# A graph kernel's first layer: messages sent in four parts, each part's sums made while the next part is sent

### What is the reference?

```python
def layer0(x, edge_index, Wn_w, Wn_b, Wg_w, Wg_b, Wa_w, Wa_b):
    row, col = (edge_index[0], edge_index[1])       # src, dst
    x_col = x[col]
    alpha = jax.nn.sigmoid(x_col @ Wa_w + Wa_b)
    neigh = x_col * alpha
    aggr = jax.ops.segment_sum(neigh, row, num_segments=x.shape[0])
    return jnp.tanh(x @ Wn_w + Wn_b + (aggr @ Wg_w + Wg_b))

h = jnp.maximum(_layernorm(x), 0.0)
x = x + layer0(h, jnp.stack([src, dst]), ...)
h = jnp.maximum(_layernorm(x), 0.0)
x = x + layer1(h, ...)   # edge softmax per dst, weighted sum of h[src], plus h @ loop_weight
```

### Which lines change?

The items are cut into four parts of 104 groups, each part with buckets of its own in the table (1248 pairs in all, 888 before). From the second part on, every group also carries a sum group of three pairs of the part before: SyncE reads the pairs back (`fetch`), ScalarE makes their six one-hots, each as Abs of the distance and then one Relu over all six (`choose`), TensorE sums (`sum_up`), VectorE adds (`add`). The last part's 108 sum groups run behind the messages, where VectorE makes three of the six one-hots. SyncE clears the ends of the next part's buckets during a part. The separate sums stage is gone. `sum_rows` is allocated from the beginning and lends its space to earlier stages; it is set to zero at the start of the second part.

The core of the diff (left out: the bucket tables made once per part, the buffers, and the code of `stage_sums0`, which is taken away):

```diff
-SEEN = (ITEMS - TILES + 1) * P
-PG = 4
-PGROUPS = -(-((SEEN + TILES * (ALIGN - 1)) // ALIGN) // PG // 2) * 2
-PAIRS = PGROUPS * PG
-SURE = SEEN // ALIGN
-SPOTS = PAIRS * ALIGN
+PARTS = 4
+SPAN = ITEMS // PARTS
+PG = 3
+PAIRS = SPAN // W * PG
+assert PAIRS >= (SPAN * P + TILES * (ALIGN - 1)) // ALIGN
+SPOTS = PARTS * PAIRS * ALIGN
+FILLS = 7
+PB = -(-PAIRS // P)
...
+            for n in range(PARTS):
+                link_up(dve.tensor_scalar(k.begin[:, n], need[:, n], float(ALIGN), float(n * PAIRS * ALIGN), ALU.mult, ALU.add))
+            link_up(dve.tensor_tensor(k.fill_at[:].rearrange("a (r t) -> a r t", r=PARTS), k.begin[0:1], total[0:1, :, 0:TILES], ALU.add))
...
+            def bring(i, r):
+                g, s = RING * i + r, r % 2
+                wait(sp, members, g - 1)
+                wait(sp, picks, g - 1)
+                sp.dma_start(wide[:, s], group(dsts, g).partition_broadcast(P)).then_inc(wide_in[s], 16)
+                sp.dma_start(high[:, s], group(highs, g).partition_broadcast(STACK)).then_inc(wide_in[s], 16)
+
+            def fetch(i, r):
+                h = RING * i + r
+                at = load_numbers(nc, mybir.EngineType.SP, row_of[:, pairs(h)], SPOTS)
+                wait(sp, totals, PG * (h - RING + 1))
+                for q in range(PG):
+                    sp.dma_start(back[:, r, q], k.table_d[bass.ds(at[q], ALIGN), :].rearrange("(p j) d -> p (j d)", j=2)
+                                 ).then_inc(back_in[r], 16)
+
+            def clear(i, n):
+                at = load_numbers(nc, mybir.EngineType.SP, k.fill_at[0:1, bass.ds((i - PER * n) * FILLS + TILES * (n + 1), FILLS)],
+                                  SPOTS - ALIGN)
+                for q in range(FILLS):
+                    sp.dma_start(k.table_d[bass.ds(at[q], ALIGN), :].rearrange("(p j) d -> p (j d)", j=2), k.zero[:]
+                                 ).then_inc(filled, 16)
+
+            def step(i, n, clears, sums):
                 for r in range(RING):
-                    g, s = RING * i + r, r % 2
-                    wait(sp, members, g - 1)
-                    wait(sp, picks, g - 1)
-                    sp.dma_start(wide[:, s], group(dsts, g).partition_broadcast(P)).then_inc(wide_in[s], 16)
-                    sp.dma_start(high[:, s], group(highs, g).partition_broadcast(STACK)).then_inc(wide_in[s], 16)
-            repeat(sp, STEPS, step)
+                    bring(i, r)
+                    if sums:
+                        fetch(i - LAG, r)
+                if clears:
+                    clear(i, n)
+
...
+            for n in range(PARTS):
+                first, more = PER * n, n < PARTS - 1
+                step(first, n, more, n >= 2)
+                if n >= 1:
+                    all_landed(n)
+                    step(first + 1, n, more, True)
+                if more:
+                    run(first + 1 + (n >= 1), first + CLEARS, n, True, n >= 1)
+                    run(first + CLEARS, first + PER, n, False, n >= 1)
+                else:
+                    run(first + 2, first + PER, n, False, True)
+
+            def late(i):
+                for r in range(RING):
+                    fetch(i, r)
+            late(LATE)
+            all_landed(PARTS)
+            with sp.Fori(LATE + 1, SUMS) as i:
+                late(i)
...
+            def begin(n):
+                wait(dve, based, RING * PER * n + n)
+                dve.tensor_copy(k.base[:, 0], k.begin[:, n]).then_inc(based, 1)
+
+            def choose(i, r):
+                h = RING * i + r
+                dve.wait_ge(back_in[r], 16 * PG * (i + 1))
+                wait(dve, totals, PG * (h - 1))
+                dve.tensor_tensor(match[:, r % 2, 0:MINE], bc(chunks[:, r, 0:MINE, D].unsqueeze(2), [P, MINE, P]),
+                                  bc(k.iota[:].unsqueeze(1), [P, MINE, P]), ALU.is_equal).then_inc(extras, 1)
+
+            def add(h, s):
+                tiles = load_numbers(nc, mybir.EngineType.DVE, tile_of[:, pairs(h)], TILES - 1)
+                dve.wait_ge(totals, PG * (h + 1))
+                for q in range(PG):
+                    wait(dve, added, PG * h + q)
+                    mine = k.rows[:, bass.ds(tiles[q], 1), :].squeeze(1)
+                    dve.tensor_tensor(mine, mine, total[:, s, q], ALU.add).then_inc(added, 1)
+
+            def step(i, n, sums):
                 for r in range(RING):
                     g = RING * i + r
                     matrices(g, r % 2, RING // 2 * i + r // 2)
+                    h = RING * (i - LAG) + r
+                    if sums and not (isinstance(h, int) and h == 0):
+                        add(h - 1, (r - 1) % 2)
                     if not (isinstance(g, int) and g == 0):
                         results(g - 1, (r - 1) % RING, i if r else i - 1)
-                    move_on(g, r % 2)
-            repeat(dve, STEPS, step)
-            results(LAST, LAST % RING, STEPS - 1)
+                    move_on(g, r % 2, n)
+
+            for n in range(PARTS):
+                if n == 1:
+                    dve.memset(k.rows[:], 0.0).then_inc(emptied, 1)
+                    dve.wait_ge(emptied, 1)
+                begin(n)
+                step(PER * n, n, n >= 2)
+                if n == 1:
+                    step(PER * n + 1, n, True)
+                with dve.Fori(PER * n + 1 + (n == 1), PER * (n + 1)) as i:
+                    step(i, n, n >= 1)
+            results(GS - 1, RING - 1, STEPS - 1)
...
+            with dve.Fori(LATE, SUMS) as i:
+                for r in range(RING):
+                    choose(i, r)
+                    add(RING * i + r - 1, (r - 1) % 2)
+            add(RING * SUMS - 1, 1)
...
+            def sum_up(i, r):
+                h = RING * i + r
+                pe.wait_ge(matches, h + 1)
+                wait(pe, added, PG * (h - 1))
+                for q in range(PG):
+                    for j in range(2):
+                        mm = pe.matmul(total[:, r % 2, q], match[:, r % 2, 2 * q + j], chunks[:, r, 2 * q + j, 0:D],
+                                       start=(j == 0), stop=(j == 1))
+                    mm.then_inc(totals, 1)
+
+            def step(i, n, sums):
                 for r in range(RING):
                     g = RING * i + r
-                    count(g, r % 2)
+                    count(g, r % 2, n)
                     product(g, r % 2)
                     kinds(g, r % 2)
                     before(g, r % 2)
-            repeat(pe, STEPS, step)
+                    if sums:
+                        sum_up(i - LAG, r)
+
+            for n in range(PARTS):
+                step(PER * n, n, n >= 2)
+                if n == 1:
+                    step(PER * n + 1, n, True)
+                with pe.Fori(PER * n + 1 + (n == 1), PER * (n + 1)) as i:
+                    step(i, n, n >= 1)
+            with pe.Fori(LATE, SUMS) as i:
+                for r in range(RING):
+                    pe.wait_ge(extras, RING * (i - LATE) + r + 1)
+                    sum_up(i, r)
 
...
+            def send(i, r):
+                g = RING * i + r
+                wait(act, landed[r], 16 * W * i)
+                act.wait_ge(summed, g + 1)
+                act.copy(rows[:, r, :, 0:D], ps_rows[:, r % 2])
+                act.copy(rows[:, r, :, D], k.src_low[:, items(g)]).then_inc(rowed, 1)
+
+            def choose(i, r, a):
+                h = RING * i + r
+                act.wait_ge(back_in[r], 16 * PG * (i + 1))
+                wait(act, totals, PG * (h - 1))
+                for n in range(a, 2 * PG):
+                    op = act.activation(match[:, r % 2, n], k.iota[:], ACT.Abs, scale=-1.0, bias=chunks[:, r, n, D:D + 1])
+                op.then_inc(distances, 1)
+                act.wait_ge(distances, h + 1)
+                act.activation(match[:, r % 2, a:2 * PG], match[:, r % 2, a:2 * PG], ACT.Relu, scale=-1.0,
+                               bias=k.ones[:, 0:1]).then_inc(matches, 1)
+
+            def step(i, sums):
                 for r in range(RING):
-                    g = RING * i + r
-                    wait(act, landed[r], 16 * W * i)
-                    act.wait_ge(summed, g + 1)
-                    act.copy(rows[:, r, :, 0:D], ps_rows[:, r % 2])
-                    act.copy(rows[:, r, :, D], k.src_low[:, items(g)]).then_inc(rowed, 1)
-            repeat(act, STEPS, step)
+                    send(i, r)
+                    if sums:
+                        choose(i - LAG, r, 0)
+
+            for n in range(PARTS):
+                step(PER * n, n >= 2)
+                if n == 1:
+                    step(PER * n + 1, True)
+                with act.Fori(PER * n + 1 + (n == 1), PER * (n + 1)) as i:
+                    step(i, n >= 1)
+            with act.Fori(LATE, SUMS) as i:
+                for r in range(RING):
+                    choose(i, r, MINE)
...
-            repeat(pool, STEPS, step)
+            for n in range(PARTS):
+                wait(pool, filled, 16 * TILES * n)
```

(162 more changed lines are left out.)

106 lines of the change are left out of this document (46 added, 60 removed).

### What does the profiler show before the change?

The page is one execution under the profiler, slowest core; times in us unless marked ns, Lnnn a source line. Parts: engine busy times, 40 slices in busy tenths (PEclk is TensorE's granted clock), DMA queues, the critical chain, the costliest instruction groups (busy, mean ns, idle before and its releaser), DMA issues. The chain is left out here.

```text
span 5663.4 us, 106183 instructions
## 1 busy us (share of the span) xinstructions
PE 3783.0 (67%) x22212; PEld 2780.1 (49%) x22317; DVE 3384.2 (60%) x9585; ACT 2003.3 (35%) x5010; POOL 3340.3 (59%) x3384
## 2 busy tenths in 40 slices
PE   1366667766666766656777655777777777777774
PEld 1254545555455555545666643444444444444443
DVE  3665555555555555557888666555555555555555
ACT  0111111111111111110000115777777777777774
POOL 1047777777777777770000007777777777777771
PEclk9588787777877788878999865555555555555555
DMA  6643333333333333325767553333333333333334
GB/s 201 136 104 87 89 90 87 89 89 89 90 89 89 88 89 89 89 80 166 194 194 194 147 133 73 79 79 79 75 78 77 77 74 77 77 76 75 78 77 107
DMA packets 493615, 573.57 MB, mean 101 GB/s; under 512 B 88101, under 2 KB 427213, under 8 KB 493204
## 3 DMA queue, kind: packets, MB, share of 16 engines
q1 hardware_dynamic: 308411, 309.61, 21.7%
q0 software_dynamic: 107328, 215.37, 14.7%
q10 hardware_dynamic: 77593, 46.15, 3.1%
HBM read 412.04 MB, written 171.56 MB: 103 GB/s over the span
## 5 line engine op out<-in xcount | busy, mean ns | idle before, releaser
L985 POOL DMA_INDIRECT message_rows<-m_rows,m_place x1664 | 1691.2, 1016 | 538.3 <-issue 468.0
L1458 POOL DMA_INDIRECT g_rows<-h_rows,g_place x1664 | 1607.3, 966 | 558.8 <-issue 420.7
L1627 PE MATMUL g_ps<-g_rows,g_member 128*128 128x129 f32 x3328 | 1200.4, 495 | 433.5 <-DVE acc L1559 257.1
L1627 PEld LDWEIGHTS g_ps<-g_rows,g_member 128*128 128x128 f32 x3328 | 832.6, 311 | 725.5 <-issue 335.9
L972 ACT COPY m_rows<-m_ps_rows 128x512 f32<-128x512 f32 x416 | 243.9, 586 | 1910.2 <-DMA message_rows<-m_rows,m_place 1882.6
L1697 ACT ACTIVATE g_member<-g_away,g_weight,g_minus 128x128 f32<-128x128 f32 x1664 | 820.0, 493 | 61.0 <-ACT g_away L1692 0.8
L1559 DVE SCALAR_TENSOR_TENSOR acc<-acc,g_shrink,g_ps 128x129 f32 x1664 | 576.5, 346 | 374.6 <-DVE acc L1559 191.3
L946 PE MATMUL m_ps_rows<-node_rows,m_member 128*128 x3328 | 635.0, 350 | 133.8 <-issue 132.8
L1692 ACT ACTIVATE g_away<-iota,dst_cols 128x128 f32<-128x128 f32 x1664 | 644.8, 387 | 0.0
L946 PEld LDWEIGHTS m_ps_rows<-node_rows,m_member 128*128 128x128 f32 x3328 | 544.9, 248 | 185.0 <-issue 184.9
L1057 PE MATMUL a_ps<-a_rows,a_pick 128*128 128x128 f32 x3552 | 456.0, 281 | 200.8 <-DVE a_pick L1031 200.8
(11 more groups left out here) (267 smaller groups left out, 4563.1 us busy)
## 6 DMA issues: line engine op xcount, KB each, us to landing
a_rows<-message_rows SPq DMA_DIRECT2D x222, 516.0 KB, 3.7
m_wide<-item_dst SPq DMA_DIRECT2D x416, 128.0 KB
g_wide<-item_dst SPq DMA_DIRECT2D x104, 512.0 KB
m_high<-item_high SPq DMA_DIRECT2D x416, 87.0 KB
message_rows<-m_rows,m_place POOLq DMA_INDIRECT x1664
g_rows<-h_rows,g_place POOLq DMA_INDIRECT x1664
message_rows<-zero ACTq DMA_DIRECT2D x1, 13674.0 KB, 59.1
message_rows<-zero SPq DMA_DIRECT2D x98, 129.0 KB, 5.4
```

What stands on the lines that cost most here:

```text
L985: pool.indirect_dma_start(k.table_d[:], bass.IndirectOffsetOnAxis(place[:, r, t:t + 1], 0), rows[:, r, t, :], None, bounds_check=SPOTS - 1 ...
L1458: pool.indirect_dma_start(rows[:, r, j, 1:D + 2], None, k.h1_d[:], bass.IndirectOffsetOnAxis(place[:, r, j:j + 1], 0)).then_inc(row_in[r], 16)
L1627: pe.matmul(ps[:, j % BANKS, 0:D + 1], member[:, j % SLOTS], rows[:, r, j, 0:D + 1], start=True, stop=True).then_inc(summed, 1)
```

### How long did it take before?

| | before |
|---|---|
| median of three runs | 5668.92 us (5668.04 to 5672.49) |
| profiled execution, its time and its span | 5665.13 us, 5663.4 us |
| busy in the span: PE, DVE, ACT, POOL | 67%, 60%, 35%, 59% |
| message stores start, first to last | 352.4 to 2549.9 us |
| sums stage: first load of the table, last add | 2561.5 us, 3182.9 us |
| 1000 to 2000 us: granted PE clock, DMA share | 0.79, 0.33 |
| 2750 to 3150 us (sums): granted PE clock, DMA share | 1.00, 0.70 |
| 3200 to 5600 us (attention): granted PE clock, DMA share | 0.52, 0.33 |

### Did it help?

The kernel now needs 2.6% more time.

| | before | after |
|---|---|---|
| median | 5670.70 us (5668.04 to 5675.52) | 5814.58 us (5812.28 to 5822.57) |
| ratio to before | 1 | 1.0255, 95% interval 1.0237 to 1.0273 |
| profiled execution, its time and its span | 5665.13 us, 5663.4 us | 5822.57 us, 5820.8 us |
| message stores start, first to last | 352.4 to 2549.9 us | 352.5 to 3026.0 us |
| last sum added | 3182.9 us | 3299.3 us |

The change makes the kernel 2.55% slower. Cut at the last message store and at the last add, the difference of the two spans (157.4 us) is: stores 2197.5 us before and 2673.5 after, +476.0; from the last store to the last add 633.0 and 273.3, -359.7; from the last add to the end 2480.5 and 2521.5, +41.0. Up to the first store both take the same, 352.4 and 352.5 us.

A forecast was written before the change was run, and what follows sets the result against it. The prediction took a closed TensorE-ScalarE cycle to bound the overlapped groups, with GpSimd waiting. 5669 - 622 (old sums stage) + 227 (tail) + 1123 (longer groups) + 25 (tables, boundaries, clear) = 6422 us; predicted 6420, range 6120 to 6730.

The forecast's parts named there:

- closed ring: Overlapped groups: product, copy, one-hots, sum, count and next product follow in one closed cycle, 8.9 us against GpSimd's 5.28.
- The direction and the mechanism of the forecast: Whole kernel: slower, chance 0.93, because no send can start in overlapped groups until the preceding sum is through.
- the length of the ring: Overlapped groups: 8.3 us a cycle plus 0.6 for slower matmuls, 8.9 us; 3.6 us over the stores' pace, 1123 us.
- TensorE's part: Overlapped groups: six pair matmuls 1.54, count 0.41, issue 0.32 and product 1.51, together 3.78 us.
- ScalarE's part: Overlapped groups: copies 0.59 + 0.20, six Abs at 0.387 and a Relu at 0.87, together 3.98 us.
- The handovers: Overlapped groups: handovers in the cycle add about 0.5 us, bringing it to 8.3 us.
- a lower clock: Overlapped groups: TensorE waits more, so slower matmuls add 0.6 us to each cycle.
- The sums behind the messages: Tail after the message stores: the last part's 108 sum groups at 2.1 us each, 227 us.
- Taking away the old stage: Sums stage behind the messages: its 622 us, 2.8 us per four pairs, go away.
- The other side of the forecast: Overlapped groups: the cycle does not bind, GpSimd still paces at 5.28 us, about 5300 us; faster at all 0.06.
- these 25 us: Message stage: larger bucket tables, part boundaries and the mid-stage clear of the sums, about 25 us.

### Why the kernel is slower, and where the forecast went wrong

**The main cause is a closed ring between TensorE and ScalarE, made by the order of the programs and not by the amount of work.** In every overlapped group ScalarE copies a product and then makes the one-hots of a sum; TensorE makes that sum right behind the product and may start the next product only then. Product, copy, one-hots, sum and next product thus follow each other in one line, 6.31 us a turn at full clock and 6.82 on average, where GpSimd's stores alone need 5.28. When TensorE made each sum one group later, with nothing else altered but the adds that follow it, the kernel took 5328.5 us, 0.9444 of the kernel before, and the stores took 2196.6 us instead of 2673.5. With VectorE making the one-hots in the old order it took 5386.7 us. Two further Abs per group, which nothing reads, cost about 107 us in the ring and nothing (5327.78 against 5328.52 us) once the sum came later.

**The direction and the mechanism of the forecast were right.** It said that the overlapped groups would be paced by this ring and the kernel slower. That GpSimd would wait for the ring was right too: of its 244.4 us of idle time between 1600 and 2200 us, 155.6 ended on places made late by VectorE, which stands behind the adds of the same sum.

**The step that failed is the length of the ring: 8.9 us forecast, 6.8 measured.** Above the stores' 5.28 us that is 3.6 us x 312 groups = 1123 us forecast, against 476 us of longer stores measured. TensorE's part was the most oversized term:

- TensorE's part was put at 3.78 us and took about 2.74 at full clock. The product had been read at a mean clock of 0.79 (1.51 us) and takes 1.12 at full clock; the issue gap of 0.32 us vanished from the ring; and the count of 0.41 us overlapped the end of the sum and the product, so that it added almost nothing. The sum itself was put slightly too low, 1.54 us against 1.60.
- ScalarE's part was put at 3.98 us and took 3.40. Six Abs were counted at six times their duration, 2.32 us, but six in a row took 1.86; the copies also overlap their neighbours by 0.1 us each. The Relu took 0.93 us, above its 0.87. The Trainium skill, in "ScalarE: Activation LUTs", section "What ACT_TABLE_LOAD costs", says that activations issued back to back overlap by about 93 ns. An estimate from that figure gives 1.86 us for six Abs of 387 ns, and the trace agrees with its 1.86.
- The handovers were put at 0.5 us; the two between the engines took 0.04 and 0.14.
- For a lower clock 0.6 us were added. The mean granted clock did not fall but rose, from 0.78 or 0.79 to 0.92. Even so the clock costs the ring nearly that much beside a turn at full clock: in every third turn it was 0.50 while the sum ran, and that turn took about 7.86 us instead of 6.31, 0.51 us per turn on average.

**The sums behind the messages were nearly right.** From the last store to the last add 273.3 us passed for 108 sum groups, 2.5 us each, where 2.1 had been forecast. In this tail TensorE's sum waits for one-hots (100.6 us), and ScalarE, which makes half of them, waits for table reads (74.8 us). Taking away the old stage and adding this tail gave back 359.7 us; 395 (622 - 227) were forecast.

**The other side of the forecast, about 5300 us if the ring did not bind, describes the kernel with the ring opened.** It did not happen in the changed kernel. With the sum one group later GpSimd sets the pace again, and the kernel took 5328.5 us on a chip where the kernel before took 5642.9; that ratio puts it at about 5355 us on the chip of the forecast.

**41 us were not forecast, and 25 us that were forecast did not show.** The forecast had these 25 us for larger bucket tables, part boundaries and the clear of the sums. The first store starts 0.1 us later than before, no wait of GpSimd between the stores of the message stage exceeds 3.6 us, and 312 groups at 6.82 us instead of 5.28 (480 us) alone account for the longer stores. The 41 us lie behind the last add, nearly all in the attention stage, whose code the change leaves alone: 2203.7 us of gathers against 2163.7, and 2200.9 when the kernel was run again. Giving the kernel before the new lengths of buffers and tables left that stage at 2166.7 us. In the changed kernel VectorE waits 49 us more there before the first instruction of a round, with no engine named as the cause. But with VectorE making the one-hots this wait was only 8 us longer than before and the gathers still took 2195.6 us. What lengthens the stage stays open.

**Traffic and added work were not the cause.** With the later sum the DMA share was 0.69 and TensorE 82% busy, and the stores kept the old pace; in the changed kernel the share was 0.60 and TensorE 66% busy.

### What carries over to other kernels?

When work is woven into a loop, write down for each engine the order of its steps and follow the waits round once: if a step of engine A waits for engine B in the same turn, and B's next step waits for A behind it, the durations add up although every engine looks half idle. Shifting the inserted consumer by one turn, with buffers that already have two slots, can open such a ring; here the stores then went at their old pace. To price a ring, take the time of a run of instructions from start to end, not the sum of their durations, and say at which granted clock each was measured.

### What did the runs show of the hardware that was not expected?

- In the ring the granted clock of TensorE alternated with the turns: with 2.30 us of waiting before each sum, every third turn had its sum at 0.50 (2.92 us for the matmuls instead of 1.60) and the others near full clock. A mean of 0.92 hides this.
- Two more Abs per group lengthened a turn by 0.58 us but the mean period by only 0.30. The waits before the sums were 2.88 us, and only two turns of 11 or 12 were slow, with a mean granted clock of 0.96: here a longer gap on TensorE did not mean a lower clock.
- An unchanged stage behind the changed one took 37 to 40 us more (1.7 to 1.8%) in both profiles of the changed kernel. A difference of totals of this size is not by itself proof about the stage that was edited.
